# The last batch's 5x5 convolution in six-block chunks: three outputs from four products

## The diff under test

The last batch keeps one chunk of four blocks (chunk 48) and does its other 60 blocks in ten "tall" chunks of six. A tall chunk computes two groups of three outputs: with blocks x0 to x3 and matrices A, B, from the four products (x1+x2)(A+B), (x1-x2)(A-B), (x0-x2)A and (x3-x1)B. The first two give half their sum and half their difference; the outputs follow by adding or subtracting. Each product is made for both groups at once in 15 matmuls of 512 columns, so 60 for a tall chunk. A-B gets its own pair of 16-bit matrices (`wd`). A tall chunk takes one step instead of two, alternates between PSUM banks 0 to 3 and 4 to 7, and its buffers lie in memory that earlier stages no longer use. Steps 153 to 157 are where the two kinds of chunk meet.

```diff
+    PLAIN, NTALL = (B - 1) * NCHUNK + 1, (NBLK - 4) // 6
+    TALL = CONV + 2 * PLAIN
+        def tall_at(n, ago):
+            f = n - TALL + ago
+            return 0 if f == -1 and ago > 0 else f if (f > 0 or ago == 0) and 0 <= f < NTALL else None
 # SyncE
+            def load_tall(f):
+                sp.wait_ge(S["fold_first"], folded(NCH) // 2)
+                sp.wait_ge(S["fold_done"], folded(NCH) // 2)
+                wait(sp, "tall_made", f - 1)
+                sp.dma_start(tall_x[:, f % 2, :, 1:1 + W], x1_dram[B - 1, :, 4 + 6 * f:11 + 6 * f, :]).then_inc(S[f"tall_in{f % 2}"], 16)
+            def store_tall(f):
+                for i, name, n in ((1, "tall_both", f + 1), (0, "tall_rows", 2 * f + 1), (2, "tall_rows", 2 * f + 2)):
+                    sp.wait_ge(S[name], n)
+                    for g in range(2):
+                        r = Q * (4 + 6 * f + 3 * g + i)
+                        sp.dma_start(out[B - 1, :, r:r + Q, :], tall_y[:, f % 2, i, g, :]).then_inc(S[f"tall_out{f % 2}"], 16)
                 if chunk_at(n, -2) is not None:
                     store_out(chunk_at(n, -2))
+                if tall_at(n, 3) is not None:
+                    load_tall(tall_at(n, 3))
+                if tall_at(n, 0) is not None:
+                    store_tall(tall_at(n, 0))
 # GpSimd
+            def tall_rows(f):
+                x, e = tall_x[:, f % 2], tall_e[:, f % 2]
+                pool.wait_ge(S["tall_pad"], f + 1)
+                G.tensor_tensor(e[:, 0], x[:, 1:5:3], x[:, 2:6:3], ALU.add)
+                G.tensor_tensor(e[:, 1], x[:, 1:5:3], x[:, 2:6:3], ALU.subtract)
+                G.tensor_tensor(e[:, 2], x[:, 0:4:3], x[:, 2:6:3], ALU.subtract)
+                G.tensor_tensor(e[:, 3], x[:, 3:7:3], x[:, 1:5:3], ALU.subtract).then_inc(S["tall_made"], 1)
+            def tall_lo(f):
...
+                pool.wait_ge(S["tall_hi"], f + 1)
+                for k in range(4):
+                    G.tensor_tensor(lo[:, k], tall_e[:, f % 2, k], hi[:, k], ALU.subtract).then_inc(S["tall_lo"], 1)
+                if tall_at(n, 1) is not None:
+                    tall_lo(tall_at(n, 1))
+                if tall_at(n, 2) is not None:
+                    tall_rows(tall_at(n, 2))
 # ScalarE
+            def normalise_tall(f):
+                g, x = gn2[:, (B - 1) % 2], tall_x[:, f % 2, :, 1:1 + W]
+                act.wait_ge(S[f"tall_in{f % 2}"], loads(f, 2))
...
+                A.activation(x, x, ACT.Identity, bias=g[:, 12:13], scale=g[:, 11:12]).then_inc(S["tall_n"], 1)
+            def tall_hi(f):
+                act.wait_ge(S["tall_made"], f + 1)
...
+                wait(act, "tall_mm", 4 * (f - 1))
+                A.copy(tall_in[0][:, f % 2], tall_e[:, f % 2]).then_inc(S["tall_hi"], 1)
+            def tall_sum(f):
+                act.wait_ge(S["tall_mm"], 4 * f + 1)
...
+                A.activation(tall_s[:, f % 2], psum[:, 4 * (f % 2), :].rearrange("p (g w) -> p g w", g=2), ACT.Identity,
+                             bias=g[:, 8:9], scale=g[:, 13:14]).then_inc(S["tall_sum"], 1)
+                if tall_at(n, 1) is not None:
+                    tall_hi(tall_at(n, 1))
                 if chunk_at(n, -2) is not None:
                     rows_out(chunk_at(n, -2), 1)
...
                     rows_out(chunk_at(n, -1), 0)
                 if chunk_at(n, 3) is not None:
                     normalise_x1(chunk_at(n, 3))
+                if tall_at(n, 0) is not None:
+                    tall_sum(tall_at(n, 0))
+                if tall_at(n, 3) is not None:
+                    normalise_tall(tall_at(n, 3))
 # VectorE
+            def tall_outputs(f):
...
+                V.scalar_tensor_tensor(y[:, 1], tall_product(f, 1), g[:, 13:14], tall_s[:, f % 2], ALU.mult, ALU.add)
+                V.scalar_tensor_tensor(tall_t[:, f % 2], tall_product(f, 1), g[:, 13:14], tall_s[:, f % 2], ALU.mult, ALU.subtract)\
+                    .then_inc(S["tall_both"], 1)
+                for i in range(2):
+                    dve.wait_ge(S["tall_mm"], 4 * f + 3 + i)
+                    V.scalar_tensor_tensor(y[:, 2 * i], tall_product(f, 2 + i), g[:, 9:10], tall_t[:, f % 2], ALU.mult, ALU.subtract)\
+                        .then_inc(S["tall_rows"], 1)
+                if tall_at(n, 2) is not None:
+                    pad_tall(tall_at(n, 2))
...
                     weights(stat2_at(n, 3))
+                if stat2_at(n, 3) == B - 1:
+                    difference_weights()
+                if tall_at(n, 0) is not None:
+                    tall_outputs(tall_at(n, 0))
 # TensorE
+            def tall_part(f):
+                if f == 0:
...
+                if f == 1:
+                    pe.wait_ge(S["cv_part"], 2 * PLAIN)
+                    pe.wait_ge(S["cv_free"], 2 * PLAIN)
+                for k in range(4):
+                    pe.wait_ge(S["tall_lo"], 4 * f + k + 1)
...
+                    passes = [(kx, xt, wt) for kx in range(KT) for xt, wt in ((0, 0), (1, 0), (0, 1))]
+                    for kx, xt, wt in passes:
+                        w = wd[:, wt, kx, :] if k == 1 else convw[:, b, wt, (2, None, 0, 1)[k], kx, :]
+                        ins = T.matmul(psum[:, 4 * (f % 2) + k, :], w, tall_in[xt][:, f % 2, k, :, 4 - kx:4 - kx + W],
+                                       start=(kx, xt, wt) == passes[0], stop=(kx, xt, wt) == passes[-1])
+                    ins.then_inc(S["tall_mm"], 1)
```

More of the change, by code:

```diff
@@ L66, in frft_conv_kernel @@
     FULL = (*range(WIDE), *range(STAT2, STAT2 + 4))
-    FIRST, LAST = -10, CONV + 2 * B * NCHUNK + 1
+    PLAIN, NTALL = (B - 1) * NCHUNK + 1, (NBLK - 4) // 6
+    TALL = CONV + 2 * PLAIN
+    FIRST, LAST = -10, TALL + NTALL - 1
+    assert 6 * NTALL + 4 == NBLK
     with ExitStack() as ctx:
@@ L126, in frft_conv_kernel @@
             gn2_v gn2_p gn2_read gn2_a gn2_done link2 w_ready
-            xc_in0 xc_in1 xc_n xc_pad xc_extra xc_dif xc_hi xc_lo cv_mm cv_part cv_free cv_out0 cv_out1""".split()
+            xc_in0 xc_in1 xc_n xc_pad xc_extra xc_dif xc_hi xc_lo cv_mm cv_part cv_free cv_out0 cv_out1
+            wd_made tall_in0 tall_in1 tall_n tall_pad tall_made tall_hi tall_lo tall_mm tall_sum tall_both tall_rows tall_out0 tall_out1""".split()
         names += [f"{n}{i}" for n in ("pol_in", "res_in", "x1_out") for i in range(SLOTS)] + [f"raw_in{i}" for i in range(RAWS)]
@@ L167, in chunk_at @@
             k, r = divmod(n - CONV + ago, 2)
-            return k if r == 0 and 0 <= k < B * NCHUNK else None
+            return k if r == 0 and 0 <= k < PLAIN else None
+        def tall_at(n, ago):
+            f = n - TALL + ago
+            return 0 if f == -1 and ago > 0 else f if (f > 0 or ago == 0) and 0 <= f < NTALL else None
+        raw_flat = raw[:, :, :, :, :].rearrange("p s c k w -> p (s c k w)")
+        tall_x = raw_flat[:, 0:14 * WP].rearrange("p (s i w) -> p s i w", s=2, i=7)
+        tall_e = raw_flat[:, 14 * WP:30 * WP].rearrange("p (s k g w) -> p s k g w", s=2, k=4, g=2)
+        tall_in = [home[:, :, :, :, :].rearrange("p s j i w -> p (s j i w)").bitcast(F16)[:, 0:16 * WP]
+                   .rearrange("p (s k g w) -> p s k g w", s=2, k=4, g=2) for home in (trf, pol)]
+        tall_y = arena[:, 0:12 * W].rearrange("p (s i g w) -> p s i g w", s=2, i=3, g=2)
+        tall_s, tall_t = (arena[:, at * W:(at + 4) * W].rearrange("p (s g w) -> p s g w", s=2, g=2) for at in (12, 16))
+        wd = sq[:, 0].rearrange("p i j w -> p (i j w)").bitcast(F16)[:, 0:2 * KT * P].rearrange("p (t k n) -> p t k n", t=2, k=KT)
+        wd_raw = sq[:, 1].rearrange("p i j w -> p (i j w)")[:, 0:KT * P].rearrange("p (k n) -> p k n", k=KT)
         def mix_bank(u):
@@ L321, in _ @@
             for h in range(2):
-                sp.wait_ge(S[f"cv_out{h}"], 32 * B * NCHUNK)
+                sp.wait_ge(S[f"cv_out{h}"], 32 * PLAIN)
+                sp.wait_ge(S[f"tall_out{h}"], 96 * ((NTALL + 1 - h) // 2))
         @block.gpsimd
@@ L372, in chunk_lo @@
                 ins.then_inc(S["xc_lo"], 1)
+            def tall_rows(f):
[6 more added lines that the diff above has]
+            def tall_lo(f):
+                hi, lo = (t[:, f % 2] for t in tall_in)
+                if f == 0:
+                    for k in range(4):
+                        pool.wait_ge(S[f"pol_out{k}"], 16 * NCH // 4)
+                pool.wait_ge(S["tall_hi"], f + 1)
+                for k in range(4):
+                    G.tensor_tensor(lo[:, k], tall_e[:, f % 2, k], hi[:, k], ALU.subtract).then_inc(S["tall_lo"], 1)
             def sum_of_squares(m):
@@ L533, in rows_out @@
                              bias=gn2[:, b % 2, 8:9], scale=gn2[:, b % 2, 9:10]).then_inc(S["cv_part"], 1)
+            def normalise_tall(f):
+                g, x = gn2[:, (B - 1) % 2], tall_x[:, f % 2, :, 1:1 + W]
+                act.wait_ge(S[f"tall_in{f % 2}"], loads(f, 2))
+                act.wait_ge(S["gn2_done"], B)
+                A.activation(x, x, ACT.Identity, bias=g[:, 12:13], scale=g[:, 11:12]).then_inc(S["tall_n"], 1)
```

(62 more changed lines are left out.)

## The computation

```python
# x: (4, 32, 256, 256) float32
x = x + conv_l0(group_norm(x))    # 2-D fractional Fourier transform of each channel;
                                  # magnitude and angle/pi (64 channels), mixed to 32 by a 32 x 64 matrix
x = x + conv_l1(group_norm(x))    # 5x5 convolution, 32 -> 32 channels, reflect padding
```

## Baseline

| | before |
|---|---|
| median of 3 runs | 1797.65 us (1797.31 to 1800.12) |
| profiled execution, own time | 1797.6 us |
| its span in the trace | 1795.8 us |
| TensorE busy in the span | 1688.8 us (94%), 8284 matmuls |
| granted TensorE clock, mean | 0.983 |
| VectorE, ScalarE, GpSimd busy | 73%, 72%, 72% |
| TensorE busy, 1650 to 1700 us / 1700 to 1750 us | 50.00 us of 50 / 50.00 us of 50 |
| VectorE, ScalarE, GpSimd busy, 1700 to 1750 us | 10.02, 21.42, 31.77 us |
| load of five row blocks, 640 KB, issue to landing | 4.7 us (median) |
| ScalarE's normalising of five blocks, 1650 us on | 1.45 us |

### One profiled run, no edit

The page is one execution under the profiler, slowest core; times in us unless marked ns, Lnnn a source line. Parts: engine busy times, 40 slices in busy tenths (PEclk is TensorE's granted clock), DMA queues, the critical chain, the costliest instruction groups (busy, mean ns, idle before and its releaser), DMA issues.

```text
span 1795.8 us, 24866 instructions
## 1 busy us (share of the span) xinstructions
PE 1688.8 (94%) x8284; PEld 854.1 (48%) x8284; DVE 1313.2 (73%) x1801; ACT 1296.5 (72%) x1785; POOL 1295.3 (72%) x1110
## 2 busy tenths in 40 slices
PE   2889999989998899999999999999999999999998
PEld 1334444445554455555555555555555544444443
DVE  7687877889888999777789998777689744443111
ACT  1488888877878899767778998777788962224443
POOL 1477777767777898878778889878878784337563
PEclk8999999999999999999999999999999999999999
DMA  4122223278863346777743447777632369963332
GB/s 134 44 77 100 91 85 106 86 276 282 276 221 125 101 135 241 246 253 262 254 143 111 137 138 259 255 244 256 223 120 83 118 213 343 348 227 111 126 122 78
DMA packets 225391, 316.53 MB, mean 176 GB/s; under 512 B 17728, under 2 KB 159216, under 8 KB 225264
## 3 DMA queue, kind: packets, MB, share of 16 engines
q1 hardware_dynamic: 225264, 314.94, 51.7%
HBM read 179.77 MB, written 134.74 MB: 175 GB/s over the span
## 4 chain that ended last, share of the span: by engine, by line
PE 69%; DVE 13%; ACT 9%; issue 6%; POOL 2%; DMA 0%; ACTq 0%; SPq 0%; DVEq 0%
PE psum L1014 31%; PE psum L970 12%; PE psum L959 12%; PE psum L993 11%; ACT L512 3%; PE psum L981 2%; DVE trf L750 2%; ACT Z L487 2%; DVE pol L773 2%; DVE bst L585 1%; ACT pol L512 1%; DVE Z L744 1%; ACT sq L501 1%; DVE sq L762 1%; ACT trf L513 1%
## 5 line engine op out<-in xcount | busy, mean ns | idle before, releaser
L1014 PE MATMUL psum<-conv_in,convw 128*128 128x512 f16 x2880 | 640.7, 379 | 4.5 <-POOL conv_in L371 3.1
L1014 PEld LDWEIGHTS psum<-conv_in,convw 128*128 128x128 f16 x2880 | 277.4, 97 | 360.5 <-issue 33.3
L970 PE MATMUL psum<-Grow,split 128*128 128x512 f16 x1536 | 366.0, 389 | 43.9 <-DVE Z L744 36.6
L371 POOL TENSOR_TENSOR conv_in<-x1t,conv_in 128x520 f16<-128x520 f32 x192 | 250.2, 1332 | 79.2 <-ACT conv_in L525 79.2
L391 POOL TENSOR_TENSOR sq<-sq,pol 128x512 f32<-128x512 f32 x128 | 171.2, 1338 | 146.3 <-ACT sq L508 146.3
L532 ACT ACTIVATE Gfull<-psum,gn 128x512 f32<-128x512 f32 x128 | 99.1, 774 | 240.4 <-PE psum L1014 173.4
L970 PEld LDWEIGHTS psum<-Grow,split 128*128 128x128 f16 x1536 | 150.8, 101 | 237.2 <-issue 72.0
L993 PE MATMUL psum<-Gcol,Z 128*128 128x254 f16 (+1 forms) x2064 | 259.5, 273 | 0.2 <-issue 0.2
L959 PE MATMUL psum<-arena,mixw 128*128 128x512 f32 x512 | 240.2, 596 | 11.8 <-issue 11.0
L744 DVE TENSOR_TENSOR Z<-psum,Z 128x1024 f16<-128x1024 f32 x128 | 156.1, 1220 | 125.2 <-ACT Z L487 125.1
L981 PE MATMUL psum<-Gfull,Z 128*128 128x512 f16 x1008 | 226.0, 381 | 6.7 <-DVE trf L750 5.7
(11 more groups left out here) (159 smaller groups left out, 2436.5 us busy)
## 6 DMA issues: line engine op xcount, KB each, us to landing
pol_dram<-pol SPq DMA_DIRECT2D x128, 512.0 KB, 2.9
arena<-pol_dram SPq DMA_DIRECT2D x128, 512.0 KB, 5.5
x1t<-x_dram SPq DMA_DIRECT2D x64, 640.0 KB, 4.7
raw<-x SPq DMA_DIRECT2D x64, 512.0 KB, 4.2
arena<-x SPq DMA_DIRECT2D x128, 256.0 KB, 5.3
x_dram<-arena SPq DMA_DIRECT2D x256, 128.0 KB, 2.8
out<-Gfull SPq DMA_DIRECT2D x256, 128.0 KB, 2.3
Zmid<-Z SPq DMA_DIRECT2D x172, 2.0 KB
```

The lines of the kernel that those rows point to most:

```text
L371: ins = G.tensor_tensor(conv_in[:, k % 2, 1, rows], x1t[:, k % 2, rows], conv_in[:, k % 2, 0, rows], ALU.subtract)
L970: ins = T.matmul(psum[:, f, :], split[:, k, xt, f, c, kb, :], Grow[:, gt, kb].rearrange("p i r -> p (i r)"), start=(kb, xt, gt) == terms[0 ...
L1014: ins = T.matmul(psum[:, 5 + n, :], convw[:, b % 2, wt, (0, 2, 1)[n], kx, :], conv_in[:, k % 2, xt, blocks, 4 - kx:4 - kx + W], start=(kx, ...
```

## Forecast, written ahead of the run

TensorE was taken as the limit in the last batch's convolution, before and after. 1797.65 - 16.3 (matmuls) - 0.8 (end) + 7.1 (wait at the start) + 0.8 (second load) = 1788.5 us, range 1784.0 to 1793.5.

## Measured

The kernel needs nearly the same time, 0.45% less.

| | before | after |
|---|---|---|
| median, same chip (6 runs each) | 1798.86 us | 1790.28 us |
| range | 1797.31 to 1800.12 us | 1789.78 to 1792.15 us |
| profiled execution, own time | 1797.6 us | 1789.9 us |
| its span | 1795.8 us | 1787.9 us |

The ratio is 0.9955 (95% interval 0.9945 to 0.9965): 8.1 us faster by the ratio, between 6.3 and 9.9 us.

The account below looks back on a forecast made before the run.

Parts of the forecast that it names:

- the 75 matmuls: Last batch's convolution on TensorE: 675 matmuls become 600, and 75 fewer at 0.217 us each save 16.3 us.
- the 12 us forecast: GpSimd per tall chunk: differences and low parts 9.9 us, plus about 1.9 us waiting for rounding, below TensorE's 13.0 us.
- The 0.8 us saved at the end: Last outputs: one VectorE step instead of a ScalarE and a VectorE step saves the last ScalarE step, 0.8 us.
- ScalarE's order: Where chunks meet: scaling precedes reading chunk 47's first product, rounding its last; TensorE loses about 7 us.
- so TensorE loses about 7 us: Chunk 48's middle product waits for the bank of chunk 47's late-read last product, instead of starting near 1638.2 us.
- A small term: Second tall load, queued behind chunk 47's stores: perhaps 0.8 us more lost.
- the 7.1 us in the sum: Loss at the start of the tall stage, TensorE waiting for a bank, entered as +7.1 us.
- The way to no gain that was named: GpSimd's new row patterns take 1.8 us beside VectorE, tall chunks over 15 us, time near 1808 us; slower given 0.05.

## Looking back

### Why the prediction held, and the term that it lacked

The change replaces 675 matmuls in the last batch by 600 (fifteen chunks of four row blocks by ten "tall" chunks of six), on an engine that had no idle time there. The prediction was 1788.5 us; the kernel took 1790.28 us where the one before took 1798.86 us.

**The main cause of the gain is the 75 matmuls.** From 1650 to 1700 us and from 1700 to 1750 us TensorE was busy 50.00 of 50 us both before and after. The ten tall chunks took 130.1 us (from 1653.83 us to the last VectorE step at 1783.93 us), 0.217 us for each of 600 matmuls. At that rate 75 fewer are 16.3 us, as predicted. GpSimd did not become the limit: its four differences of blocks at 1.30 us, ScalarE's rounding at 1.92 us and GpSimd's four low parts (what the rounding to 16 bits leaves over) at 1.18 us make 11.8 us, against the 12 us forecast and 13.0 us of TensorE for a tall chunk. The 0.8 us saved at the end came too: the last matmul is followed by one VectorE step of 0.75 us instead of a ScalarE step and a VectorE step.

**The main cause of what is missing of it is ScalarE's order.** The prediction said that ScalarE would scale the first tall chunk before it read one of the last old products, and round it before it read another, so that TensorE would lose about 7 us waiting for a PSUM bank. It lost 0.91 us for the first read and 5.85 us for the second, 6.8 us. With only the rounding and the second read exchanged, the kernel took 1782.09 us, 15.7 us below the kernel before on the same chip, and the 5.85 us wait was gone, as was the low clock behind it (next paragraph). The work of the tall chunks was not late, though only by 0.4 us: in that run the first low part was ready near 1645.4 us and TensorE came to it at 1645.79 us. In the changed kernel only the read stood behind that work in the queue.

**The step that failed: "so TensorE loses about 7 us" counted the wait alone.** Behind the wait the granted clock was 0.50, the level of 1.2 GHz, until about 1650.3 us, and 30 matmuls took 9.4 us instead of 6.5 us: 2.9 us more that the sum did not have; it put nothing for the clock. That the wait itself causes this was shown in the kernel before: with copies on ScalarE that made TensorE wait 5.67 us, or 2.92 us, the clock was at 0.50 behind the wait, and that kernel took 1805.23 and 1803.10 us against 1798.8 us; with a wait of 1.12 us the clock stayed at 1.00 and it took 1799.92 us against 1797.83 us. The Trainium skill's page "TensorE: Matmul & The Clock Gate", Part 1, says that the slow clock is the default, which activity lifts; the traces agree, with 0.50 behind an idle stretch and 1.00 again under steady matmuls.

**A small term was too large.** The load of the second tall chunk, queued behind the stores of an old chunk, was to cost 0.8 us. It is queued there, but TensorE did not wait for it: the first low part of that chunk was ready at about 1662.0 us (GpSimd started at 1660.82 us) and the last old bank was free at 1662.2 us (the add at 1661.45 us and its 0.75 us), while the second tall chunk started at 1653.83 + 13.0 = 1666.8 us. Even with the clock at full speed that would have been 1663.9 us. With the read ahead of the rounding, TensorE had no wait there either.

The sum with the measured terms: -16.3 - 0.8 + 6.8 + 2.9 = -7.4 us, where the prediction had -9.2 us. Measured were 8.1 us by the ratio (6.3 to 9.9 us). The spans of the two profiled executions differ by 7.9 us, of which 0.7 us lie ahead of the change (the row of the statistics' matmul stands at 1619.13 us after and 1619.82 us before), so 7.2 us belong to it. The missed 2.9 us, less the 0.8 us of the second load and 0.3 us by which the wait was shorter than the 7.1 us in the sum, make the predicted gain 1.8 us too large by these terms: that the forecast came as near as it did is in part luck, as its errors partly cancel. That the time too lay 1.8 us above 1788.5 us is chance: the sum started from 1797.65 us, and beside the changed kernel the one before took 1798.86 us.

**The way to no gain that was named did not come.** GpSimd's operations on the new row patterns were to slow down to 1.8 us beside VectorE and bring the time near 1808 us; the differences took 1.30 us and the low parts 1.18 us. That price does not follow from its own figures either. The 6.69 us that it pointed to are three low parts, 2.2 us each; and eight operations at 1.8 us with 1.9 us of rounding would make 16.3 us for a tall chunk and not 15 us, 33 us more in ten, so near 1821 us.

### What to carry to other kernels

Where a new stage is joined to an old one, go through each engine's fixed order at the joint: an operation for the next stage that waits for a long preparation must not stand ahead of a read that frees a bank which TensorE needs now. Here two calls exchanged brought the ratio to the kernel before from 0.9955 to 0.9913, nearly as much again as the change itself. And a wait of TensorE has to be priced with the clock behind it: look at the granted clock in narrow stretches after every idle time of some microseconds, since busy shares do not show it.

### What the runs showed of the hardware

The time that TensorE spent at a granted clock of 0.50 after it resumed was not the same after waits of like length. After 5.85 us in the changed kernel it was about 5.9 us (1644.44 to 1650.3 us), after 5.67 us in the kernel with added copies about 3.8 us (1644.08 to about 1647.9 us), and after 2.92 us about 3 us (1641.42 to about 1644.5 us). The stretches say where the difference lies. In the changed kernel the clock stayed at 1.00 for most of the wait and fell at about 1643.5 us (0.96 from 1638 to 1644 us), 0.9 us before TensorE resumed. In the kernel with the 5.67 us wait it had fallen at about 1641.0 us already (0.76 from 1640 to 1642 us), 3.0 us before TensorE resumed, so more of the time at 0.50, about 6.8 us in both, was idle time that cost nothing more. Why it fell later in the one wait than in the other is not settled by these runs. And four copies, 7.28 us of added ScalarE work, cost TensorE only 1.12 us, because ScalarE started them in its own idle time: added work delays what stands behind it only by what the idle time ahead does not hold.
